# Second attention layer: scaling the running states on ScalarE instead of VectorE

### What does this kernel compute?

```python
def _node_attn(q, k, ea, index, n_nodes, w1, b1, w2, w3, b3):
    h = leaky_relu(concatenate([q, k, ea], axis=-1) @ w1 + b1, 0.2)
    h = h.reshape(-1, N_HEADS, HEAD_DIM)              # 2 heads of 64
    logits = einsum('ehd,hd->eh', h, w2)
    m = segment_max(logits, index, num_segments=n_nodes)
    e = exp(logits - m[index])
    z = segment_sum(e, index, num_segments=n_nodes)
    alpha = e / (z[index] + 1e-16)
    v = (concatenate([k, ea], axis=-1) @ w3 + b3).reshape(-1, N_HEADS, HEAD_DIM)
    return segment_sum(alpha[..., None] * v, index, num_segments=n_nodes)
```

### What does the change do?

In the second layer, each scaling of a state (one VectorE multiplication of 128x130 with a broadcast share) becomes two ScalarE operations, one for each head, 128x65 each, with the share as the scale of each partition. The one buffer for the scaled state becomes two, one for each unit of a group, and a semaphore of its own (`rescaled`) counts the scalings. ScalarE does the first scaling at the head of its step and the second after its first copy of lines (recv) or after the mask (sent). The first layer keeps its scalings on VectorE and its order, with the new buffers and semaphore.

```diff
-        scaled = ph.sb("scaled", [P, W])
+        scaled = [ph.sb(f"scaled{k}", [P, W]) for k in range(SPAN)]
...
+        def before(g, k):
+            return state[g % STATE][:, k - 1, :] if k else state[(g - 1) % STATE][:, SPAN - 1, :]
...
             def scale_state(k):
                 def take(g):
-                    n, u = SPAN * g + k, g % STATE
-                    before = state[u][:, k - 1, :] if k else state[(u - 1) % STATE][:, SPAN - 1, :]
+                    n = SPAN * g + k
                     dve.wait_ge(kept, n + 1)
-                    after(dve, stated, 2 * n)
-                    v.tensor_tensor(scaled[:, :]..., before..., keep[g % 4][:, k, :]..., ALU.mult).then_inc(stated, 1)
+                    after(dve, stated, n)
+                    v.tensor_tensor(scaled[k][:, :]..., before(g, k)..., keep[g % 4][:, k, :]..., ALU.mult).then_inc(rescaled, 1)
...
             def add_state(k):
...
-                    dve.wait_ge(stated, 2 * n + 1)
+                    dve.wait_ge(rescaled, n + 1)
...
-                in_step(GROUPS, *hots, (t, scale_state(0)), (s, sum_z), (t, add_state(0)), (lag_weigh, subtract), (s, leak), (t, scale_state(1)),
+                in_step(GROUPS, *hots, (s, sum_z), (t, add_state(0)), (lag_weigh, subtract), (s, leak),
                         (m, fold_tiles), (s, times_w2), (t, add_state(1)), ...
...
         @block.scalar
...
+            def scale_state(k):
+                def take(g):
+                    n = SPAN * g + k
+                    act.wait_ge(kept, n + 1)
+                    act.wait_ge(ready, 5)
+                    after(act, stated, n)
+                    for h in range(H):
+                        last = nc.scalar.activation(scaled[k][:, h * X:(h + 1) * X], before(g, k)[:, h * X:(h + 1) * X], ACT.Copy,
+                                                    scale=keep[g % 4][:, k, h:h + 1])
+                    last.then_inc(rescaled, 1)
+                return take
...
+            elif hot_rows is None:
+                in_step(GROUPS, (t, scale_state(0)), (0, make_mask), (t, scale_state(1)), (lag_weigh, raise_), copies[0], (0, take_turned), *copies[1:],
+                        (lag_max, keep_of))
             else:
-                in_step(GROUPS, *firsts, copies[0], (lag_weigh, raise_), *copies[1:], (lag_max, widen), (lag_max, keep_of))
+                in_step(GROUPS, (t, scale_state(0)), copies[0], (t, scale_state(1)), (lag_weigh, raise_), *copies[1:], (lag_max, widen),
+                        (lag_max, keep_of))
```

More of the change, by code:

```diff
@@ L1154, in attend_pass @@
         spread, less, raised, weighed, summed, stated = (ph.sem(n) for n in ("spread", "less", "raised", "weighed", "summed", "stated"))
+        rescaled = ph.sem("rescaled")
         own_in = [ph.sem(f"own_in{u}") for u in range(OWN)]
@@ L1285, in take @@
                 def take(g):
-                    n, u = SPAN * g + k, g % STATE
-                    before = state[u][:, k - 1, :] if k else state[(u - 1) % STATE][:, SPAN - 1, :]
+                    n = SPAN * g + k
                     dve.wait_ge(kept, n + 1)
-                    after(dve, stated, 2 * n)
-                    v.tensor_tensor(scaled[:, :].rearrange("p (h x) -> p h x", h=H), before.rearrange("p (h x) -> p h x", h=H),
-                                    keep[g % 4][:, k, :].unsqueeze(2).broadcast_to([P, H, X]), ALU.mult).then_inc(stated, 1)
+                    after(dve, stated, n)
+                    v.tensor_tensor(scaled[k][:, :].rearrange("p (h x) -> p h x", h=H), before(g, k).rearrange("p (h x) -> p h x", h=H),
+                                    keep[g % 4][:, k, :].unsqueeze(2).broadcast_to([P, H, X]), ALU.mult).then_inc(rescaled, 1)
                 return take
@@ L1297, in take @@
                     dve.wait_ge(summed, g + 1)
-                    dve.wait_ge(stated, 2 * n + 1)
+                    dve.wait_ge(rescaled, n + 1)
                     if k == 0 and g >= STATE:
                         dve.wait_ge(state_out[u], 16 * (g // STATE))
-                    v.tensor_tensor(state[u][:, k, :], scaled[:, :], SUMS[:, k * W:(k + 1) * W], ALU.add).then_inc(stated, 1)
+                    v.tensor_tensor(state[u][:, k, :], scaled[k][:, :], SUMS[:, k * W:(k + 1) * W], ALU.add).then_inc(stated, 1)
                 return take
@@ L1377, in sums @@
                 pe.wait_ge(weighed, g + 1)
-                after(pe, stated, 2 * SPAN * g)
+                after(pe, stated, SPAN * g)
                 for c in range(G):
@@ L1427, in keep_of @@
                 act.wait_ge(fallen, g + 1)
-                after(act, stated, 2 * SPAN * (g - 3))
+                after(act, rescaled, SPAN * (g - 3))
                 for k in range(SPAN):
@@ L1431, in keep_of @@
                     nc.scalar.activation(keep[g % 4][:, k, :], fall[g % 2][:, k, :], ACT.Exp, bias=gate[:, n:n + 1]).then_inc(kept, 1)
-            copies = [(lag_line, copy_lines(q)) for q in range(CHUNKS)]
-            firsts = [] if layer == 2 else [(0, extend)]
-            if hot_rows is None:
-                in_step(GROUPS, (0, make_mask), *firsts, (lag_weigh, raise_), copies[0], (0, take_turned), *copies[1:], (lag_max, keep_of))
-            else:
-                in_step(GROUPS, *firsts, copies[0], (lag_weigh, raise_), *copies[1:], (lag_max, widen), (lag_max, keep_of))
+            def scale_state(k):
[9 more added lines that the diff above has]
+                return take
+            copies = [(lag_line, copy_lines(q)) for q in range(CHUNKS)]
+            t = lag_state
+            if layer == 1:
+                in_step(GROUPS, (0, extend), copies[0], (lag_weigh, raise_), *copies[1:], (lag_max, widen), (lag_max, keep_of))
+            elif hot_rows is None:
+                in_step(GROUPS, (t, scale_state(0)), (0, make_mask), (t, scale_state(1)), (lag_weigh, raise_), copies[0], (0, take_turned), *copies[1:],
+                        (lag_max, keep_of))
+            else:
+                in_step(GROUPS, (t, scale_state(0)), copies[0], (t, scale_state(1)), (lag_weigh, raise_), *copies[1:], (lag_max, widen),
+                        (lag_max, keep_of))
         @block.sync
@@ L1469, in store_state @@
             def store_state(g):
-                sp.wait_ge(stated, 2 * SPAN * (g + 1))
+                sp.wait_ge(stated, SPAN * (g + 1))
                 sp.dma_start(states[SPAN * g:SPAN * (g + 1), :, 0:W].rearrange("n p w -> p n w"), state[g % STATE][:, :, :]).then_inc(state_out[g % STATE], 16)
```

### Where does the old version spend its time?

One profiled execution on the slowest core, in us unless ns is written; L12 is line 12 of the kernel. 1 busy time (PEld: TensorE's weight loads), 2 busy tenths in 40 slices (PEclk: granted clock), 3 DMA queues, 4 the chain that ended last, 5 costly groups with the idle time before them and its releaser, 6 DMA issues. The chain is left out here.

```text
span 13004.1 us, 197251 instructions
## 1 busy us (share of the span) xinstructions
PE 7924.4 (61%) x55829; PEld 5834.5 (45%) x55829; DVE 8106.9 (62%) x24665; ACT 4646.5 (36%) x11986; POOL 7714.8 (59%) x7609
## 2 busy tenths in 40 slices
PE   2666632444477762477731566655666669867767
PEld 1444532444355551355520455544444434455555
DVE  9710532222499986599962899978999957522221
ACT  1343101222166660477720334334444423323320
POOL 5777456777577765777746566645666500067760
PEclk7888865555699996799965898878999989888885
DMA  5999864333777775677765988876777721122132
GB/s 170 301 309 311 248 209 131 105 104 104 187 210 212 212 174 179 187 214 214 213 149 150 231 255 256 255 187 203 200 200 200 187 61 29 36 53 52 52 47 85
DMA packets 1997775, 2236.94 MB, mean 172 GB/s; under 512 B 331915, under 2 KB 1627296, under 8 KB 1996635
## 3 DMA queue, kind: packets, MB, share of 16 engines
q1 hardware_dynamic: 1631195, 1189.67, 31.5%
q0 software_dynamic: 365504, 1034.65, 29.8%
HBM read 1529.77 MB, written 696.92 MB: 171 GB/s over the span
## 5 line engine op out<-in xcount | busy, mean ns | idle before, releaser
L1500 POOL DMA_INDIRECT l_attend_rows<-pair_table,idx_d x1856 | 1940.3, 1045 | 630.3 <-issue 559.6
L744 POOL DMA_INDIRECT l_sum_gat<-l_hw,idx_s x928 | 905.5, 976 | 1299.4 <-DVEq L927 1013.7
L876 DVE TENSOR_TENSOR acc<-acc,bank 128x129 f32 x1392 | 403.4, 290 | 1996.3 <-PE bank L863 1801.6
L1500 POOL DMA_INDIRECT l_attend_sent_gat<-latent_table,idx_s x928 | 977.2, 1053 | 735.5 <-DVE l_attend_sent_prod L1208 393.3
L1500 POOL DMA_INDIRECT l_attend_recv_gat<-latent_table,idx_d x928 | 989.6, 1066 | 607.0 <-DVE l_attend_recv_prod L1208 357.2
L1415 ACT CAST l_attend_lines<-bank 128x512 bf16<-128x512 f32 x1856 | 1031.3, 580 | 178.0 <-PE bank L1362 83.4
L744 POOL DMA_INDIRECT l_neigh_x<-y,idx_d x928 | 889.1, 958 | 305.8 <-issue 281.3
L639 POOL DMA_INDIRECT rows_by_dst<-edges_row,edges_pos_d x830 | 829.1, 999 | 266.4 <-issue 241.0
L1359 PE MATMUL bank<-ident_bf,l_attend_hot 128*128 128x512 bf16 x1856 | 719.9, 388 | 351.5 <-ACT l_attend_lines L1415 350.6
L863 PE MATMUL bank<-l_neigh_x,l_neigh_oh 128*128 128x129 f32 x1856 | 477.8, 438 | 622.9 <-issue 609.8
L1362 PE MATMUL bank<-ident_bf,l_attend_line_bf 128*128 128x128 bf16 x7424 | 724.5, 221 | 0.0
(11 more groups left out here) (496 smaller groups left out, 23565.8 us busy)
## 6 DMA issues: line engine op xcount, KB each, us to landing
l_attend_hot<-one_hots_by_dst SPq DMA_DIRECT2D x464, 256.0 KB
l_attend_recv_rows<-rows_by_dst SPq DMA_DIRECT2D x232, 512.0 KB
l_attend_sent_rows<-rows_by_src SPq DMA_DIRECT2D x232, 512.0 KB
rows_by_edge<-edges_row SPq DMA_DIRECT2D x166, 650.0 KB
l_attend_own<-own_pair SPq DMA_DIRECT2D x928, 99.0 KB
states<-l_attend_state SPq DMA_DIRECT2D x464, 136.0 KB
l_edges_x<-rows_by_dst SPq DMA_DIRECT2D x232, 264.0 KB
one_hots_by_dst<-l_neigh_hot SPq DMA_DIRECT2D x232, 256.0 KB, 2.4
```

The lines of the kernel that those rows point to most:

```text
L744: pool.indirect_dma_start(out=self.gat[u][:, c, 0:self.width], out_offset=None, in_=self.table, in_offset=bass.IndirectOffsetOnAxis(ap=sel ...
L876: kit.nc.vector.tensor_tensor(into, into, kit.bank[g.u][:, k * width:(k + 1) * width], ALU.add).then_inc(added[g.u], 1)
L1500: pool.indirect_dma_start(out=into[g % n][:, c, :], out_offset=None, in_=table, in_offset=bass.IndirectOffsetOnAxis(ap=index[:, g * G + c: ...
```

### What were the times without the change?

| | value |
|---|---|
| time, median of 3 runs (lowest, highest) | 12,995.59 us (12,990.47, 13,003.08) |
| profiled execution: its own time / its span | 13,006.17 / 13,004.1 us |
| VectorE (DVE) busy | 8,106.9 us, 62% of the span |
| ScalarE (ACT) busy | 4,646.5 us, 36% |
| TensorE (PE) busy / granted clock | 7,924.4 us, 61% / 0.816 |
| GpSimd (POOL) busy | 7,714.8 us, 59% |
| scalings in recv (L1290), first to last start | 464, from 7,220.8 to 8,744.5 us, median 294 ns |
| scalings in sent (L1290), first to last start | 464, from 8,837.6 to 10,450.7 us, median 286 ns |

### Did it help?

New time over old: 0.9976, so close to no change.

| | before | after |
|---|---|---|
| median of 13 runs (lowest, highest) | 13,003.26 us (12,990.47, 13,014.80) | 12,971.96 us (12,959.64, 12,980.52) |
| ratio to before, 95% interval | | 0.9976 (0.9967 to 0.9984) |
| profiled execution, own time / span | 13,006.17 / 13,004.1 us | 12,972.75 / 12,971.0 us |
| VectorE / ScalarE busy | 8,106.9 / 4,646.5 us | 7,953.9 / 5,061.2 us |

The kernel became 31 us faster, a clear gain, but well under half of the forecast 82 (12,996 to 12,914). The two passes went opposite ways. A step is measured here from one start of the maximum's last subtraction (`fall`) to the next, worked out from the start times in the trace; the first 200 steps of a pass are regular, the last 31 are irregular.

The account below looks back on a forecast made before the run. VectorE's in-order work was taken to set the step in both passes, 6.5 us in recv and 6.9 in sent. The sum was 12,996 - 97 (sent) + 15 (recv) = 12,914 us, range 12,860 to 12,975.

Parts of the forecast that it names:

- VectorE's in-order work sets the step, and a scaling holds it for 0.21 us: Both second-layer passes: moving two scalings frees 0.42 us of VectorE per step, 195 us over 464 steps if nothing waits instead.
- In recv the first addition starts 0.3 us later, 0.21 us come back: 0.1 us a step, 20 us lost: Recv: ScalarE's first scaling, behind the previous step's exponentials, delays the first addition; perhaps 0.1 us a step lost, 20 us.
- The second scaling has over a microsecond of VectorE work to hide behind: Both passes: ScalarE's second scaling of a step was to finish behind over a microsecond of VectorE work.
- In sent the full 0.42 us, 97 us over 232 steps: Sent: the one-hot comparison (0.6 us) stands between, so the addition does not wait; 0.42 us a step saved, 97 us.
- The way to a slower kernel: ScalarE's four operations take 0.3 us or more each without overlap: recv loses 0.35 us a step, about 13,025 us; slower 0.05.
- If recv's wait stays hidden, the time is near 12,820: Recv: case in which the first addition's wait for ScalarE's scaling costs nothing, giving a time near 12,820 us.

### Why was the prediction wrong?

It named the right direction and the right wait, and said 12,914 us where 12,972 was measured: a gain of 82 us was forecast and one of 31 us came (12,971.96 against 13,003.26 us). By the trace the pass over edges by source (sent) won 65 us where 97 were forecast, and the pass over edges by destination (recv) lost 36 where 15 were. So about 32 us of the miss lie in sent and 21 in recv. That 12,972 us is still 3 us inside the stated range of 12,860 to 12,975 does not make either size right.

The main cause of the small gain: in recv ScalarE does the first scaling of a step behind two exponentials that wait for VectorE's last instruction of the step before, so VectorE, relieved of 0.4 us of work, waits 0.42 us for ScalarE. With only that scaling moved ahead of the exponentials the kernel took 12,878 us against 13,011, 133 us less than before the change instead of 31. This wait the prediction had seen. What it had not seen, and what made its sum miss most, is TensorE: in sent each scaling stands ahead of a table that TensorE needs, and at half clock TensorE's sums then come too late.

- "VectorE's in-order work sets the step, and a scaling holds it for 0.21 us": right. In sent the usual step fell from 6.91 to 6.51 us; with the first scaling moved in recv it fell there from 6.35 to 5.97.
- "In recv the first addition starts 0.3 us later, 0.21 us come back: 0.1 us a step, 20 us lost": the mechanism was right, the term too small. The addition came 0.33 us later and 0.19 came back, 0.14 us in the usual step, 28 in 200; with 5 us in the last 31 of 232 steps and 3 from the slow steps of the next point recv lost 36 us. The text said 20 us and the sum took 15.
- "The second scaling has over a microsecond of VectorE work to hide behind", a term put at nothing: failed in recv. There it stands behind a copy of lines that waits for TensorE. When TensorE ran at half clock, ScalarE waited for that copy's input (1.2 us in one such step) and the second addition waited in turn: the second additions came 17 us later in 200 steps, of which 14 were hidden, as the first additions, waiting for ScalarE already, lost 6 us to late sums instead of 20. With the first scaling back on VectorE and the second left on ScalarE, VectorE still waited 16.4 us, 60 times; with the first scaling ahead of the exponentials it waited 16.7 us, and 2.3 us once the second stood ahead of that copy too.
- "In sent the full 0.42 us, 97 us over 232 steps": failed in its size, 65 us by the trace. The usual step did win 0.40 us, but the last 31 of the pass's 232 steps, irregular before too (in recv's end VectorE waited up to 7.6 us for TensorE), won 3 us where the sum had 13, and the mean of the others came to lie 0.11 us over the median (before 0.01), about 20 us in 200 steps. The prediction looked only at VectorE and ScalarE. Each scaling put in front of a table that TensorE needs used up TensorE's reserve ahead of its sums (its wait for the weighed rows fell from 38.9 to 0.5 us in 400), so a dip of the clock now delayed VectorE: 47 first additions in 200 were late, before 3, and 42 of the 47 came with a dip. With the tables first, VectorE's waits for TensorE in the pass fell from 23.6 to 8.7 us (before the change 6.7), though the clock dipped no less often (47 times against 41 in 1,230 us).
- The way to a slower kernel, four operations that do not overlap: the two operations of a scaling took 0.57 us together and one 0.34, so it did not come. In its section "Rules for kernel authors" the Trainium skill ("ScalarE: Activation LUTs") budgets about 0.3 us for an activation and 0.83 ns for an element, by which one of 65 columns would take an estimated 0.35 us. The trace agrees with that for a single one (336 ns), and back to back they start about 0.24 us apart. The same section says to use VectorE and not ScalarE for multiplications. Here the measurement decides otherwise, since VectorE was the full engine and ScalarE idle: with the first scaling well placed the kernel came to be 1.05% faster than before the change.
- "If recv's wait stays hidden, the time is near 12,820": the full 0.42 us in both passes is 195 us, which gives 12,801. The case did not come.

What stays open: part of the longer mean in sent. The tables-first order brought its first 200 steps from 1,324 to 1,315 us only, since it made second scalings late in turn; an order that has both was not tried. Nor was it tried what brings the clock dips about, or why the change made them more frequent in sent (41 after, 29 before).

### What carries over to other kernels?

Work moved off a full engine onto an idle one is worth what the idle engine's program order lets it be: ask of each moved operation what stands ahead of it and what that waits for, and place it in the idle gap before such a wait if its inputs are ready there. Moved work must also leave the third engine its reserve; read that from what it waits for (a wait for the bottleneck engine is reserve) and check it at half TensorE clock, where this kernel's sums took 2.07 us instead of 1.13. Multiply a gain per step only with the steps that the bottleneck governs.

### What did the runs show of the hardware?

The granted TensorE clock fell to half (1.2 GHz) for stretches in the middle of regular work: 74 of them, some 270 us in all, between 7,250 and 8,500 us of the kernel before, in which TensorE stood idle for up to 2.9 us of a 6.4 us step waiting for VectorE, and 29 between 8,920 and 10,150, where its idle time was split in shorter pieces (up to 1.3 us each). With the change the second pass had 41. Here the two levels of the clock turned a reserve that was enough in the usual step into a wait in about a quarter of the steps (47 of 200 in sent). A single step read from a timeline does not show that; the mean against the median of the steps does.
